# Mixture-of-experts blocks: up weights copied to a fixed place as stationary operand, evictions on two engines

## What was changed

The up weights of each block are first copied by ScalarE from their place in `w_flat` to a fixed ring `wb` of two pairs. They are now the stationary operand and the transposed rows the moving one, so that the product is the hidden rows already transposed, and the transposes of the hidden rows (`turn_hidden`) go. The square reads SBUF instead of PSUM. The two results of a pair go to banks of their own, one evicted by VectorE and one by ScalarE. TensorE loads the offsets of four pairs in front of the down products; ScalarE loads the offsets too, of 16 pairs at a time. The ring of result rows `yb` has two pairs instead of three.

```diff
@@ -892,6 +892,7 @@
         rb = early[:, 1024:1536].rearrange("p (b n) -> p b n", b=2)
         hTb = early[:, 1536:2048].rearrange("p (b n) -> p b n", b=2)
         yb = early[:, 2048:2048 + YRING * 2 * D].rearrange("p (b u d) -> p b u d", b=YRING, u=2)
+        wb = early[:, 3072:4096].rearrange("p (b u n) -> p b u n", b=WRING, u=2)
         acc = early[:, NT * D:2 * NT * D].rearrange("p (t d) -> p t d", t=NT)
 
         w_shared = w_all[:, SH0:SH0 + SHARED, :]
@@ -1102,30 +1103,24 @@
                                                        x_in[:, p % XRING, u, c * P:(c + 1) * P], ident[:])
                     last.then_inc(S["m_T"], 1)
 
-                def up(p, at):
+                def up(p):
                     pe.wait_ge(S["m_xT"], p + 1)
+                    pe.wait_ge(S["m_wb"], p + 1)
                     if p >= 2:
                         pe.wait_ge(S["m_R"], p - 1)
                     for u in range(2):
                         for c in range(DC):
-                            last = nc.tensor.matmul(ps[:, 2 + p % 2, u * P:(u + 1) * P], xTb[:, p % 2, (2 * u + c) * P:(2 * u + c + 1) * P],
-                                                    w_flat[:, bass.ds(at[2 * p + u] + c * P, P)], start=(c == 0), stop=(c == DC - 1))
+                            last = nc.tensor.matmul(ps[:, 2 + p % 2, u * P:(u + 1) * P], wb[:, p % WRING, u, c * P:(c + 1) * P],
+                                                    xTb[:, p % 2, (2 * u + c) * P:(2 * u + c + 1) * P], start=(c == 0), stop=(c == DC - 1))
                     last.then_inc(S["m_U"], 1)
-
-                def turn_hidden(p):
-                    pe.wait_ge(S["m_R"], p + 1)
-                    if p >= 2:
-                        pe.wait_ge(S["m_Q"], p - 1)
-                    for u in range(2):
-                        last = nc.tensor.transpose(ps[:, 4 + p % 2, u * P:(u + 1) * P], rb[:, p % 2, u * P:(u + 1) * P], ident[:])
-                    last.then_inc(S["m_Th"], 1)
 
                 def down(p, at):
                     pe.wait_ge(S["m_Q"], p + 1)
                     if p >= 2:
-                        pe.wait_ge(S["m_Y"], 2 * (p - 1))
+                        pe.wait_ge(S["m_Y0"], p - 1)
+                        pe.wait_ge(S["m_Y1"], p - 1)
                     for u in range(2):
-                        last = nc.tensor.matmul(ps[:, 6 + p % 2, u * D:(u + 1) * D], hTb[:, p % 2, u * P:(u + 1) * P],
+                        last = nc.tensor.matmul(ps[:, 4 + 2 * u + p % 2, 0:D], hTb[:, p % 2, u * P:(u + 1) * P],
                                                 w_flat[:, bass.ds(at[2 * p + u] + D, D)], start=True, stop=True)
                     last.then_inc(S["m_D"], 1)
 
@@ -1137,17 +1132,15 @@
                     if i < PAIRS:
                         turn(i)
                     if 1 <= i <= PAIRS:
-                        p = i - 1
+                        up(i - 1)
+                    if i >= 3:
+                        p = i - 3
                         if p % 4 == 0:
                             loaded = nc.values_load_multi_w_load_instructions(
                                 offsets[0:1, 2 * p:2 * p + 8], engines=(mybir.EngineType.PE,), min_val=0, max_val=(E - 1) * 2 * D)[1]
                             for n, value in enumerate(loaded):
                                 at[2 * p + n] = value
-                        up(p, at)
-                    if 2 <= i <= PAIRS + 1:
-                        turn_hidden(i - 2)
-                    if i >= 3:
-                        down(i - 3, at)
+                        down(p, at)
 
             @block.scalar
             def _(act):
@@ -1187,28 +1180,47 @@
                 shared_take(2)
                 shared_take(3)
 
+                act.wait_ge(S["r_offsets"], 2)
+                act.wait_ge(S["m_w"], 48 * (-(-SH0 // 4)))
+                act.wait_ge(S["m_wlast"], 48)
+                at = {}
+
+                def stage(p):
+                    if p % 16 == 0:
+                        loaded = nc.values_load_multi_w_load_instructions(
+                            offsets[0:1, 2 * p:2 * p + 32], engines=(mybir.EngineType.Activation,), min_val=0, max_val=(E - 1) * 2 * D)[1]
+                        for n, value in enumerate(loaded):
+                            at[2 * p + n] = value
+                    if p >= WRING:
+                        act.wait_ge(S["m_U"], p - WRING + 1)
+                    for u in range(2):
+                        last = nc.scalar.copy(wb[:, p % WRING, u, :], w_flat[:, bass.ds(at[2 * p + u], D)])
+                    last.then_inc(S["m_wb"], 1)
+
+                stage(0)
                 for i in range(PAIRS + 3):
                     if i < PAIRS:
                         act.wait_ge(S["m_T"], i + 1)
                         if i >= 2:
                             act.wait_ge(S["m_U"], i - 1)
                         nc.scalar.copy(xTb[:, i % 2, :], ps[:, i % 2, :]).then_inc(S["m_xT"], 1)
+                    if i + 1 < PAIRS:
+                        stage(i + 1)
+                    if 2 <= i < PAIRS + 2:
+                        p = i - 2
+                        act.wait_ge(S["m_R"], p + 1)
+                        if p >= 2:
+                            act.wait_ge(S["m_D"], p - 1)
+                        nc.scalar.activation(hTb[:, p % 2, :], rb[:, p % 2, :], ACT.Square).then_inc(S["m_Q"], 1)
                     if i >= 3:
                         p = i - 3
+                        b = 2 * p + 1
                         act.wait_ge(S["m_D"], p + 1)
                         act.wait_ge(S["m_pick"], 4 * (p + 1))
-                        for u in range(2):
-                            b = 2 * p + u
-                            if p >= YRING:
-                                scattered(act, b - 2 * YRING)
-                            nc.scalar.activation(yb[:, p % YRING, u, :], ps[:, 6 + p % 2, u * D:(u + 1) * D], ACT.Copy,
-                                                 scale=weight[:, b:b + 1]).then_inc(S["m_Y"], 1)
-                    if 2 <= i < PAIRS + 2:
-                        p = i - 2
-                        act.wait_ge(S["m_Th"], p + 1)
-                        if p >= 2:
-                            act.wait_ge(S["m_D"], p - 1)
-                        nc.scalar.activation(hTb[:, p % 2, :], ps[:, 4 + p % 2, 0:2 * P], ACT.Square).then_inc(S["m_Q"], 1)
+                        if p >= YRING:
+                            scattered(act, b - 2 * YRING)
+                        nc.scalar.activation(yb[:, p % YRING, 1, :], ps[:, 6 + p % 2, 0:D], ACT.Copy,
+                                             scale=weight[:, b:b + 1]).then_inc(S["m_Y1"], 1)
 
             @block.gpsimd
             def _(pool):
@@ -1238,7 +1250,7 @@
                                                      in_=rows[:, t, :], in_offset=None).then_inc(S["m_scatter"], 16)
                 for n in range(BLOCKS):
                     p, u = n // 2, n % 2
-                    pool.wait_ge(S["m_Y"], n + 1)
+                    pool.wait_ge(S[f"m_Y{u}"], p + 1)
                     pool.wait_ge(S["m_goal"], p + 1)
                     nc.gpsimd.indirect_dma_start(out=y_dram, out_offset=bass.IndirectOffsetOnAxis(ap=goals[:, n:n + 1], axis=0),
                                                  in_=yb[:, p % YRING, u, :], in_offset=None,
@@ -1349,7 +1361,7 @@
                 nc.vector.tensor_copy(of_block[:], ps[:, 4, 0:BLOCKS]).then_inc(S["r_table"], 1)
                 dve.wait_ge(S["r_table"], 1)
 
-                for i in range(PAIRS + 1):
+                for i in range(PAIRS + 3):
                     if i < PAIRS:
                         dve.wait_ge(s_x[i % XRING], 16 * (i // XRING + 1))
                         if i >= 2:
@@ -1367,8 +1379,16 @@
                         nc.vector.tensor_copy(goals[:, 2 * p:2 * p + 2], goals_f[:, 2 * p % 4:2 * p % 4 + 2]).then_inc(S["m_goal"], 1)
                         dve.wait_ge(S["m_U"], p + 1)
                         if p >= 2:
-                            dve.wait_ge(S["m_Th"], p - 1)
+                            dve.wait_ge(S["m_Q"], p - 1)
                         nc.vector.tensor_scalar(rb[:, p % 2, :], ps[:, 2 + p % 2, 0:2 * P], 0.0, None, ALU.max).then_inc(S["m_R"], 1)
+                    if i >= 3:
+                        p = i - 3
+                        b = 2 * p
+                        dve.wait_ge(S["m_D"], p + 1)
+                        if p >= YRING:
+                            scattered(dve, b - 2 * YRING)
+                        nc.vector.tensor_scalar(yb[:, p % YRING, 0, :], ps[:, 4 + p % 2, 0:D], weight[:, b:b + 1],
+                                                None, ALU.mult).then_inc(S["m_Y0"], 1)
 
                 dve.wait_ge(S["m_acc"], 16)
                 dve.wait_ge(S["m_x2"], 16)
@@ -1403,7 +1423,7 @@
 assert BLOCKS >= NT * K_TOP + E - 1 and BLOCKS % 2 == 0
 PAIRS = BLOCKS // 2
 ZERO_ROWS = BLOCKS * P // (B - 1)
-XRING, YRING = 8, 3
+XRING, YRING, WRING = 8, 2, 2
 TO = D + E
 ROW = TO + E
 SH0 = E - SHARED - 2
```

(4 more changed lines are left out.)

## The computation

```python
def relu2(x):
    return jnp.square(jax.nn.relu(x))
...
tidx, tw = _route(xf.astype(jnp.float32), router_w, correction_bias)   # 8 of 64 experts for each row
combine = jnp.zeros((T, E), xf.dtype).at[jnp.arange(T)[:, None], tidx].add(tw.astype(xf.dtype))

def body(acc, ew):
    wu, wd, c = ew                                    # wu: 256 x 128, wd: 128 x 256
    return (acc + c[:, None] * (relu2(xf @ wu) @ wd), None)
routed, _ = jax.lax.scan(body, jnp.zeros_like(xf), (up_w, down_w, combine.T))
shared = relu2(xf @ shared_up_w) @ shared_down_w
return (routed + shared).reshape(B, S, Hd)
```

## The kernel as it stood

| what | value |
|---|---|
| median of 3 runs (lowest, highest) | 1842.25 us (1829.49, 1848.33) |
| profiled execution, its time | 1838.49 us |
| profiled execution, its span | 1836.8 us |
| first transpose of the loop starts | 1408.2 us |
| last down product of the loop ends | 1736.8 us |
| loop, per pair of blocks | 3.42 us |
| 1600 to 1700 us, busy | TensorE 84.7, VectorE 39.9, ScalarE 47.7, GpSimd 57.8 us |
| granted TensorE clock, 1600 to 1700 us | 0.89 |
| chain of waits, 1400 us to the end | L1111 23.2%, L1128 21.6%, L1383 12.8%, issue 9.1%, L1101 8.3%, L1120 5.3% |

### Profiler output for the unedited kernel

How to read it: one execution, slowest core, us unless ns; L and a number is a source line. 1 busy time by engine, 2 the same in 40 slices (tenths; PEclk the granted TensorE clock), 3 DMA queues, 4 the chain that set the end, 5 groups by cost and what they waited for, 6 DMA issues and landing times. The chain is left out here.

```text
span 1836.8 us, 22484 instructions
## 1 busy us (share of the span) xinstructions
PE 1299.9 (71%) x6641; PEld 643.8 (35%) x6641; DVE 954.8 (52%) x3598; ACT 758.6 (41%) x1458; POOL 519.1 (28%) x444
## 2 busy tenths in 40 slices
PE   5577998986989976989978989682002888888600
PEld 3312322331323332322332222451002777777500
DVE  3274685664676664675667762390001343343378
ACT  1203555653556643556645657210001454444300
POOL 2512221003221003221000000137774565565500
PEclk9757999997999987999988989896555899898855
DMA  4547214129214139114130010685446666665281
GB/s 146 160 124 296 110 55 122 39 62 339 89 55 122 38 71 351 68 55 123 37 73 11 1 36 1 194 243 211 157 155 218 199 186 189 184 189 152 76 356 34
DMA packets 154119, 244.63 MB, mean 133 GB/s; under 512 B 20074, under 2 KB 135797, under 8 KB 151936
## 3 DMA queue, kind: packets, MB, share of 16 engines
q1 hardware_dynamic: 111952, 163.21, 29.5%
q0 software_dynamic: 17408, 42.00, 6.2%
q10 hardware_dynamic: 24624, 37.75, 5.5%
HBM read 130.93 MB, written 120.34 MB: 137 GB/s over the span
## 5 line engine op out<-in xcount | busy, mean ns | idle before, releaser
L598 ACT ACTIVATE probs<-ps 128x512 f32<-128x512 f32 (+1 forms) x832 | 469.0, 600 | 417.6 <-PE ps L532 417.0
L443 DVE CUSTOM_DVE_ANT_0 ps<-ps,bias 128x401 f32<-128x401 f32 (+1 forms) x768 | 416.3, 610 | 234.6 <-PE ps L436 232.8
L532 PE MATMUL ps<-q_aug,k_flat 99*128 99x512 bf16 (+1 forms) x832 | 320.2, 399 | 99.0 <-issue 68.1
L436 PE MATMUL ps<-k_flat,q_aug 96*128 96x401 bf16 (+1 forms) x1024 | 339.5, 358 | 44.1 <-DVE mx L443 32.1
L436 PEld LDWEIGHTS ps<-k_flat,q_aug 96*128 96x128 bf16 x1024 | 101.5, 99 | 377.0 <-DVE mx L443 267.3
L1243 POOL DMA_INDIRECT y_dram<-early,goals x192 | 190.2, 990 | 147.3 <-ACT early L1204 96.8
L543 PE MATMUL ps<-probs,v_aug 128*17 128x512 f32 (+1 forms) x1664 | 228.5, 622 | 0.5 <-ACT probs L598 0.5
L228 POOL TENSOR_TENSOR rstd<-ve,power 128x4 f32<-128x4 f32 x12 | 12.4, 1032 | 588.2 <-DVE ve L215 588.2
L443 DVE CUSTOM_DVE_ANT_0 ps<-ps,bias_next 128x401 f32<-128x401 f32 (+1 forms) x256 | 138.3, 610 | 74.9 <-PE ps L436 74.9
L1101 PE MATMUL ps<-ident,rows 128*128 128x128 f32 x384 | 62.9, 291 | 157.3 <-DMA rows<-xs_dram 157.3
L1361 DVE SCALAR_TENSOR_TENSOR work<-columns,of_block,rows 128x64 f32<-128x64 f32 x384 | 86.1, 280 | 157.0 <-DMA rows<-xs_dram 156.9
(11 more groups left out here) (191 smaller groups left out, 1351.6 us busy)
## 6 DMA issues: line engine op xcount, KB each, us to landing
xs_dram<-no_row ACTq DMA_DIRECT2D x3, 12288.0 KB, 50.9
rows<-xs_dram SPq DMA_DIRECT2D x96, 384.0 KB, 3.7
k_flat<-k_dram SPq DMA_DIRECT2D x16, 1200.8 KB, 7.8
w_flat<-y_dram SPq DMA_DIRECT2D x4, 4096.0 KB, 25.9
mask_sb<-in_mask SPq DMA_DIRECT2D x16, 800.5 KB, 7.9
k_dram<-parts SPq DMA_DIRECT2D x24, 384.0 KB, 3.1
w_flat<-in_up_w SPq DMA_DIRECT2D x30, 256.0 KB, 5.7
w_flat<-in_down_w SPq DMA_DIRECT2D x15, 512.0 KB, 5.5
```

The lines of the kernel that those rows point to most:

```text
L436: nc.tensor.matmul(ps[:, n % MAX_BANKS, 0:w], q_aug[0:ROWS, slot, j, t * P:(t + 1) * P], k_aug[0:ROWS, slot, j, c0:c0 + w], start=True, st ...
L443: nc.vector.tensor_tensor_reduce(out=ps[:, n % MAX_BANKS, 0:w], in0=ps[:, n % MAX_BANKS, 0:w], in1=terms[:, t, c0:c0 + w], scale=1.0, scal ...
L532: last = nc.tensor.matmul(ps[0:w, bk, :], k_aug[:, SLOT[g], j, k * P:k * P + w], q_aug[:, SLOT[g], j, :], start=not masked, stop=True, ski ...
L598: nc.scalar.activation(probs[0:KW[k], n % PRING, :], ps[0:KW[k], score_banks[n % len(score_banks)], :], ACT.Exp, scale=HD ** -0.5).then_in ...
```

## A guess before measuring

The prediction took TensorE's dense order to set the pace for three pairs in four, with a stall at its offset loads at the fourth. Terms of 33 - 22 - 7 = +4 us gave 1845 us, range 1812 to 1880 us.

## On the chip

The edit cost 0.57% of the run time.

The kernel after takes 1849.44 us (1840.19 to 1861.74, 20 runs), the kernel before 1838.19 us (1829.49 to 1848.33, 20 runs). The ratio is 1.0057 with an interval of 1.0037 to 1.0077: some 10 us slower, within 1%. The profiled execution of the kernel after is its fastest run, with a span of 1838.5 us; its loop goes from 1406.3 to 1737.1 us, 330.8 us or 3.45 us a pair, against 3.42 before. Where the 10 us lie is therefore not read from one trace but from the experiments. That the shape of the loop has changed completely is plain in one.

What follows compares the result with a forecast made beforehand.

Steps and rivals of the forecast that it cites:

- forecast sum of +4 us: Over the loop of 96 pairs: 33 us added by ScalarE's loads, 22 and 7 us removed on TensorE's path.
- the ring of result rows: At GpSimd's scatters, 2.57 us a pair: with two buffers in place of three less can be caught up; no size given.
- The removed transposes: On TensorE's path, dropping the transposes of the hidden rows saves about 0.23 us a pair, 22 us over the loop.
- TensorE's own loads: Loads of offsets now standing behind the up products save perhaps 0.3 us per load, 7 us in all.
- the lower clock behind the stall: At every fourth pair, after 2.35 us without work, TensorE's up products take 1.61 us instead of 1.06.
- three pairs in four as 2.4 us apart: In the loop's trace, repeating every four pairs, three come 2.4 us apart, TensorE's dense order setting the pace.
- ScalarE's bursts: ScalarE loads 32 offsets at a time, six times; after what TensorE hides, 5.5 us are left each, 33 us.
- the scatter's price: At GpSimd, each scatter needs 984 ns and a gap of 0.30 us, 2.57 us a pair.
- The rival of the prediction: ScalarE's loads fall into existing stalls, the loop comes to 3.1 us a pair, near 1815 us; faster by over 1%: 0.32.

## Looking back

### Why the prediction was right, and which of its terms were wrong

The forecast was 1845 us within 1812 to 1880, most likely within 1%. 1849.44 us was measured against 1838.19 us before, ratio 1.0057. The forecast sum of +4 us stood on 1842.25 us, the median of three runs of the kernel before. The total came out right because two terms were missed by about the same amount with opposite signs: the gain at TensorE's loads of offsets came out some 42 us larger than forecast, and the ring of result rows, which had no price, cost 37 to 38 us. That they cancelled is luck, and no step of the prediction led to it.

**The main cause.** A gain of 66 to 68 us is given back by two costs of 37 to 40 us each: ScalarE stops for some 8.9 us whenever it loads 32 offsets, and result rows wait for scatters to land in a ring of two pairs. With the ring of result rows at three pairs (the staged weights in another free tensor) and ScalarE's offsets loaded eight at a time, the kernel after took 1772.35 us (ratio 0.965, 0.9598 to 0.9702). With the ring at three alone it took 1811.25 us. With ScalarE's later loads left out and the ring at two it took 1809.3 us, with both 1771.94 us. So 1838 - 68 + 38 + 39 = 1847 us, and 1849 us is what was measured.

**The removed transposes: "about 0.23 us a pair ... so 22 us".** About right. Stall-free pairs are 2.42 us apart before and 2.19 us after, 0.23 us or 22 us over the loop, and 17 to 20 us of gain are left when the effect of the moved load, priced next, is taken off. That remainder holds the split of the evictions too.

**TensorE's own loads: "perhaps 0.3 us per load of offsets ... 7 us".** This is the first failed term. Moving these loads behind the up products alone, in the kernel before, took it from 1838.45 to 1789.58 us: 48.9 us, or 2.0 us for each of 24 loads. Two things were missed. The sequencer runs ahead of its engine: at one load of the kernel after it began with 2.3 us of products still to run (1579.5 to 1581.85 us), where before it had 1.2 us (1565.7 to 1566.93 us); with a fetch that was also 0.45 us shorter, the idle time at these two loads was 0.75 us in place of 2.35. In the kernel before with the loads moved, the mean pause fell from 2.23 to 1.61 us, 15 us over 24 loads. And the prediction read the lower clock behind the stall (1.61 us in place of 1.06) but gave the sum nothing for it, and counted three pairs in four as 2.4 us apart where the rows have two: the pair behind the stall took 4.18 us at the lower clock. With the loads moved, the granted clock from 1420 to 1660 us rose from 0.91 to 1.00, that is from a mixture of the two levels to 2.4 GHz throughout. By an estimate this is the larger part, 27 us: four pairs of the kernel before took 13.3 us on the mean and 12.18 us where its clock stayed up. What in the new order keeps the clock up is not shown. It is not the length of the single pause, since in the kernel before pauses of 2.11 and 2.26 us were followed by fast up products (1.15 us) and one of 2.16 us by slow ones (1.69 us).

The Trainium skill, page "Advanced Engine Details and Errata", section "Engine Queue Depths", gives TensorE a queue of 64 instructions and ScalarE one of 8. The trace agrees in so far as the load began while 2.3 us of products were still to run; no run here shows the depth itself.

**ScalarE's bursts: "5.5 us are left, six times 33 us".** Nearly right: 39 to 40 us by the runs. There are five in the loop, as the first lies ahead of it. TensorE's pauses at them are 4.0 to 8.7 us, 5.8 us on the mean, so the 5.5 us were well read; what makes five of them cost more than 33 us is at least in part the lower clock behind each, 2.07 us for down products that take 1.03. The reading behind the term holds: what costs is one burst that outlasts the two staged pairs, not the loading as such. The same 192 offsets in bursts of eight cost nothing that could be measured (1772.35 us against 1771.94 us with the later loads left out). Most of a burst is the sequencer's handling of each offset, 0.22 us each on ScalarE, 0.29 us on TensorE, while the fetch was 0.54 to 1.00 us for eight and 2.0 to 2.5 us for 32.

**The ring of result rows: "less can be caught up".** This is the second failed term: it was named and given no price, and it costs 37 to 38 us. The prediction took the scatter's price as GpSimd's 0.98 us and a gap of 0.30 us. What holds a buffer is the time to the landing: on the chain that ended last such pieces are 3.1 to 6.4 us long. One buffer can be followed: its scatter began at 1544.40 us and landed 4.38 us later, ScalarE refilled it from 1548.89 us, and its next scatter began at 1550.14 us. That is 5.74 us for one turn of the ring. In a ring of two pairs it makes 2.87 us a pair, above the 2.19 us of TensorE's stall-free pairs and the 2.57 us of GpSimd; in a ring of three, by the same figures, 1.91 us, below both. The runs agree: with ScalarE's later loads left out GpSimd started 154 scatters in 240 us with a ring of two, 3.12 us a pair, and 183 with a ring of three, 2.62 us a pair. VectorE and ScalarE waited 53.7 and 47.1 us for landings in the loop of the kernel after; no such wait is in the list of the kernel before.

The Trainium skill, page "DMA: Bandwidth & Descriptors", section "Anatomy of one DMA — SWDGE (gpsimd) path", has a fixed cost of about 2.0 us and bytes over 436 GB/s. For the 128 KB of one scatter that is an estimate of 2.3 us; the pieces of the trace are longer, and the trace decides.

**The rival of the prediction** was that ScalarE's bursts would fall into stalls that are there anyway. That did not happen: leaving them out gave 40 us.

**The ring in the kernel before.** There two buffers in place of three cost only 6 us (1846.07 against 1840.3 us), though ScalarE waited 35.3 us of a 240 us stretch for landings and TensorE got 22.8 us of new pauses. TensorE's pauses at its loads of offsets stayed nearly as they were (40.1 us before, 36.6 us with the ring of two), so the new waits did not fall into them. The granted clock rose instead, from 0.91 to 1.00, and gave back, by an estimate, some 27 of 32 us. The small net cost was thus no sign that the ring of two was cheap.

### What to carry to other kernels

Put a sequencer's register loads right behind the work that keeps its engine busy the longest, in bursts shorter than what the consumers have buffered: here the place was worth 49 us, more by the clock than by the pauses themselves, and the size of the burst 39 us. Before a ring is made smaller to find room, price its buffers by one whole turn, from the issue of the store over its landing and the refill to the next issue, against the pace that the loop will have after the change. Where TensorE's clock changes levels within a loop, look at it before a time is put down to waits. When two effects are forecast to cancel, price each by itself, since the total says nothing about either.

### What the runs showed of the hardware

- A pause of 8.69 us left TensorE at half speed for the next groups (2.07 us for the down products in place of 1.03 us, then 1.92 us for up products in place of 1.06). Pauses of 1.5 to 1.8 us, one in some 11.5 us, left it at 2.4 GHz throughout (granted clock 1.00, kernel before with the loads moved).
- Between these the length of a pause did not decide. In the kernel before, pauses of 1.9 to 2.6 us, one in every 12 to 14 us, gave a mixture of both levels (0.91): behind one of 2.26 us the up products took 1.15 us, behind one of 1.89 us they took 1.93 us. With a ring of two in the same kernel TensorE stood longer in all (59.4 us of 240 in place of 40.1), and the granted clock was 1.00.
- A load of offsets does not cost in proportion to its size: on ScalarE 0.54 to 1.00 us for eight, 2.0 to 2.5 us for 32; on TensorE 0.59 to 1.15 us for eight. The handling of each value, 147 ns and a check of 18 ns, is what grows.
- With both costs gone GpSimd starts 182 scatters in 240 us, one in 1.32 us, and its own minimum by the rows is 0.98 + 0.30 = 1.28 us. The loop is then at the issue rate of the scatters; that this is its next limit was read from the trace and not tried.
